# Four picked rows per body instead of three in the edge passes of layers 0 and 3, with a PSUM bank for the spread row

## The chip, the cores and the metric

The kernel runs on one NeuronCore of a Trainium2 chip. The metric is the device time of one launch in microseconds (us). Engines are named as in the profile: PE (TensorE), DVE (VectorE), ACT (ScalarE), POOL (GpSimd) and SP (SyncE, which here only issues DMAs).

## The reference

Four graph layers on 3,125 nodes of 128 features and 100,000 edges sorted by destination. Each layer normalises the nodes, makes a table with one row per node, and then sums, for each node, weighted rows of the sources of its edges:

```python
# layer 0 (one attention score per source, softmax over the edges of a node)
score = s[src]; ex = exp(score - seg_max[dst]); a = ex / denom[dst]
h_new = segment_sum(h[src] * a[:, None], dst)
# layer 1 (three heads, edge features), layer 2 (eight linear maps, normalised sum, no softmax)
# layer 3 (eight heads of 16)
s = leaky_relu(scores_src[src] + scores_tgt[tgt]); e = exp(s - max(s))
att = e / (denom + EPS)
out = segment_sum(p[src] * att[:, :, None], tgt)
```

What costs is the gather `table[src]` for 100,000 edges and the sum by destination, four times.

## The kernel before

One function, `row_pass(L, W)`, makes the edge pass of each layer L. The edges stand in 832 steps of 128. Two steps are a group, whose edges all go to one block of 128 nodes. Four steps are a hand (`HAND`), eight hands are a body (`BODY` = 32 steps), and there are 26 bodies. The 25 blocks of nodes have an accumulator `acc` in SBUF (the tile A1, which the trace calls A).

The program of each engine is written out by hand as a loop over 12 pairs of bodies (an even one, q = 0, and an odd one, q = 1) and two last bodies outside the loop. Within a body it goes through the hands h = 0 to 7, and every engine works its own list in order; only semaphores tie them.

- **Gathering.** The rows of a body lie in one of two halves of a ring (`gath` for even bodies, a part of A for odd ones). While the engines work on hand h of body i, POOL fetches the rows of hand h for body i + 2, one indirect DMA per step (L386), as soon as `rows_used` says that the old ones have been read. 
- **Picked rows.** The first `PN = PICKS[L]` steps of each body are not fetched by POOL. PE spreads the row of 128 source numbers over the partitions (`spread_row`, L963, into `spread_src`), DVE compares it with the 25 blocks of node numbers and so makes 25 one-hot matrices (`pick_hots_of`, L628), PE multiplies these with the table, kept in SBUF as three bf16 parts (`pick`, L986, 25 matmuls in a burst of 13 and a burst of 12, at two successive hands), and DVE adds the three parts into the ring (`keep_pick`, L645). Pick k has its bursts at hands 2k and 2k + 1. Picks are made in the 24 bodies of the loop.
- **The sum by destination.** A one-hot of the destinations per step (`hot`, L665 on DVE; in layer 3 `hot3`, L557 and L562 on ACT), a weighted row per step (L596 on ACT; in layer 3 L825 on DVE), four matmuls per hand (L1012), and two additions of a PSUM group to its block of `acc` (L855), each behind a register load of the block's number.
- **Scores.** The scores of body i + 1 are made in body i, at the hands in `stages`: in layer 0 from h = 1 (`score`, L689, which waits until all rows of body i + 1 have landed) to h = 6; in layer 3 at h = 3 (`score3`, with `read_dst`, L675), h = 4 and h = 5.
- **Destinations in layers 1 and 3.** At hands 6 and 7 PE makes two halves of the scores by destination (`spread_dst`, L914, groups of eight matmuls behind register loads, L910) in banks 6 and 7 for DVE's `read_dst`.

A few lines that the steps need:

```python
PICK_HANDS = HANDS // PN if PN else 0          # 2 for three picks and for four
for j in range(PN if h == 0 else 0, HAND):     # POOL, the steps that it fetches
if h == min(k * PICK_HANDS + PICK_BURSTS, HANDS - 1):
    keep_pick(i, q, k)                         # DVE
if picks and h % PICK_HANDS == 0 and h // PICK_HANDS < PN:
    spread_next(i, q, h)                       # PE
```

Of the kernel before, what the change touches and what calls it, by code (L numbers as in the profile page):

```python
# [24 lines left out]
P = 128  # L25
# [20 lines left out]
DEPTH = 2  # L46


PICKS = {0: 3, 1: 0, 2: 4, 3: 3}
AHEAD = {0: 64, 1: 0, 2: 12, 3: 16}  # L50
TILES = -(-E // P)
GROUPS_NEEDED = (TILES + NB - 1 + NB * (GROUP - 1)) // GROUP
# [11 lines left out]
def build_gnn(nc, x, src, dst, edge_attr, L0_mask, L0_W, L0_attn, L1_W, L1_We, L1_as, L1_ad, L1_ae,  # L64
              L1_gb, L1_lW, L1_lb, L1_g, L1_b, L2_W, L2_b, L2_Wd, L2_bd, L3_Wp, L3_Ws, L3_as, L3_at, out):
    ctx = ExitStack()
    with ctx:
# [5 lines left out]
        def sem(name):  # L73
            layer_sems.append(nc.alloc_semaphore(name))
            return layer_sems[-1]
# [74 lines left out]
        ps = ctx.enter_context(nc.psum_tensor("ps", [P, 8, 512], F32))  # L150
# [105 lines left out]
        def row_pass(L, W):  # L256
# [45 lines left out]
            if DW:  # L302
                dst_in = [sem(f"L{L}_dst_in{half}") for half in range(2)]
                dst_spread, dst_read = sem(f"L{L}_dst_spread"), sem(f"L{L}_dst_read")
# [4 lines left out]

            PN = PICKS[L]  # L310
            PICK_HANDS = HANDS // PN if PN else 0
            PICK_BURSTS = min(PICK_HANDS, 3)
            if PN:
                src_in = [sem(f"L{L}_src_in{q}") for q in range(2)]
                part_cut, part_left = sem(f"L{L}_part_cut"), sem(f"L{L}_part_left")
                pick_hot, picked, pick_kept = sem(f"L{L}_pick_hot"), sem(f"L{L}_picked"), sem(f"L{L}_pick_kept")
                pick_row = sem(f"L{L}_pick_row")
                rest = hs[:] if L == 2 else tab3 if L == 3 else tab[:, :, 0:width]
                chunks = ((0, 15), (15, NB)) if L == 0 else ((0, NB),)
                cuts = 3 * len(chunks)  # L320
                triple = A1[:, 3400:3400 + -(-NB * width * 3 // 2)].bitcast(BF16)[:, 0:NB * width * 3].rearrange("p (b j w) -> p b j w", j=3, w=width)
                pick_src = [a_edge[:].rearrange("p c h -> p (c h)")[0:1, q * PN * P:(q + 1) * PN * P] for q in range(2)]
                pick_home = {0: hs[:].rearrange("p b f -> p (b f)"), 2: A3[:, 3328:3328 + NP], 3: A3[:, 0:NP]}[L]
                pick_hots = [pick_home[:, j * NP // 2:(j + 1) * NP // 2].bitcast(BF16).rearrange("p (b e) -> p b e", e=P) for j in range(2)]
                pick_banks = (2, 3)
                spread_src = ps[:, 7 if L == 0 else 6, 0:P]

            def group_sums(h, g):

# [38 lines left out]
            with nc.Block() as block:  # L368
# [516 lines left out]
                def _(pe):  # L885
# [71 lines left out]
                    def spread_row(i, q, k):  # L957

                        if k == 0:
                            pe.wait_ge(src_in[q], (i + 2 - q) * 8)  # L960
                        if k or not isinstance(i, int):
                            pe.wait_ge(pick_hot, i * PN + k)
                        pe.matmul(spread_src, ones[0:1, :], pick_src[q][0:1, k * P:(k + 1) * P], start=True, stop=True).then_inc(pick_row, 1)  # L963

                    def spread_next(i, q, h):

                        k = h // PICK_HANDS
                        if L == 3 and h >= 4:
                            pe.wait_ge(dst_read, i + 2)
                        if k + 1 < PN:  # L970
                            spread_row(i, q, k + 1)
                        else:
                            spread_row(i + 1, 1 - q, 0)
# [17 lines left out]
                    def body(i, q, last):  # L991
                        for h in range(HANDS):
                            picks = PN and not isinstance(i, int)
                            if picks and h % PICK_HANDS == 0 and h // PICK_HANDS < PN:
                                spread_next(i, q, h)
                            pe.wait_ge(hot_ready, i * HANDS + h + 1)

                            pe.wait_ge(flushed, i * (HANDS * GPH) + (h + 1 + 2 * HANDS - DEPTH) * GPH)
                            if L == 2:
                                pe.wait_ge(rows_of[q][h], landed(i, q, h))  # L1000
                                if PN and h == 0:
                                    pe.wait_ge(pick_kept, (i + 1) * PN)
                            else:
                                pe.wait_ge(rows_used, i * HANDS + h + 1 + 2 * HANDS)
                            if L == 1:
                                pe.wait_ge(dve_rows, i * HANDS + h + 1 + 2 * HANDS)
                            if L == 3:
                                pe.wait_ge(extras_ready, i * HANDS + h + 1 + 2 * HANDS)
                            for j in range(HAND):
                                s = (h % SLOTS) * HAND + j  # L1010
                                rhs = ring[q][:, h * HAND + j, 0:D] if L == 2 else row_slots(s, 1)[0][1][:, 0, 0:W]
                                mm = pe.matmul(group_sums(h, j // GROUP), hots[s], rhs,  # L1012
                                               start=(j % GROUP == 0), stop=(j % GROUP == GROUP - 1))
                            mm.then_inc(multiplied, 1)
                            if h in stages[L] and not last:
                                stages[L][h](i + 1, 1 - q)
                            if picks:
                                pick(i, q, h)
                            if DW and h in (6, 7) and not isinstance(i, int):
                                spread_dst(i + 2, h - 6)  # L1020
# [160 lines left out]
        with nc.Block() as block:  # L1181
# [239 lines left out]
            def _(dve):  # L1421
# [149 lines left out]
                for c in range(NCH):  # L1571
                    dve.wait_ge(chunk_turned, c + 1)
                    dve.tensor_copy(WS[:, c * CH:(c + 1) * CH, 0:H1], ps[:, 2 + c % 2, 0:H1 * CH].rearrange("p (k s) -> p s k", k=H1)).then_inc(chunk_kept, 1)

        acc = row_pass(0, D + 5)


# [29 lines left out]
        with nc.Block() as block:  # L1607
# [41 lines left out]
            def _(pe):  # L1649
                turn_blocks(pe, hs, a1_norm, a1_turned, a1_kept)  # L1650
                pe.wait_ge(a1_kept, TG)
                node_products(pe, hT, U, 2 * H1, (a1_u, 1), a1_done, per_bank=NB)

        acc = row_pass(1, H1 * D + 2 * H1)


# [141 lines left out]
        with nc.Block() as block:  # L1798
# [60 lines left out]
            def _(pe):  # L1859
                pe.wait_ge(a2_in, 32)  # L1860
                turn_blocks(pe, hs, a2_norm, a2_turned, a2_kept)
                node_products(pe, hT, Wd, K2, (a2_kept, TG), a2_done, per_bank=NB)

        acc = row_pass(2, D)

        end_layer()
# [313 lines left out]
```

## Time and profile before

| | |
|---|---|
| median of 3 runs | 4506.03 us (4502.62 to 4512.47) |
| the profiled execution | 4521.52 us, of which the profile's span is 4519.7 us |
| POOL busy | 3019.1 us, 67% |
| PE busy | 3175.7 us, 70% |
| DVE busy | 3009.0 us, 67% |
| ACT busy | 1876.6 us, 42% |

The profiled execution took 4521.52 us, a little above the three timed ones. Busy shares are means over four passes with different mixes of work and the node stages between them. The pass of layer 0 stands at about 180 to 1125 us of the span, that of layer 1 ends by 2260 us, that of layer 2 runs until about 3400 us, and that of layer 3 from about 3530 us to the end of the trace. DMA_INDIRECT on POOL is the issue of one gather.

### The profile page before, as it was taken

Reading aid. Unit: us, or ns where it says so; the run is one execution under the profiler, and the core shown is the slowest. Engines: PE = TensorE matmul, PEld = TensorE weight load, DVE = VectorE, ACT = ScalarE, POOL = GpSimd, SP = SyncE. Lnnn points to the kernel's source line nnn. Section 1 sums busy time; section 2 is a strip of 40 time slices with the busy share of each in tenths; the row PEclk is TensorE's granted clock in tenths of the full one; section 3 lists DMA queues with packets and bytes.
Section 4 is the critical chain, followed back from the end, with each engine's and each line's share of the span. In section 5 each row is a group of like instructions: output and inputs, shape, how many; then the busy total and the mean of one; then the engine's idle time right before and its main releaser. Section 6 shows DMA issues by size and latency. Waiting matters only on the chain. (4 is left out here: it accounts for less than half of the span.)

```text
span 4519.7 us, 80555 instructions
## 1 busy us (share of the span) xinstructions
PE 3175.7 (70%) x16714; PEld 2096.2 (46%) x16715; DVE 3009.0 (67%) x8615; ACT 1876.6 (42%) x5456; POOL 3019.1 (67%) x3117
## 2 busy tenths in 40 slices
PE   6477777776267777777763877777756588787785
PEld 6355544545134343434442555555533355555554
DVE  3477777766556666666686777777735577767775
ACT  1255555555156566566661000000004455555555
POOL 4577777774477777777704777777751777777773
PEclk6588888887578888888885999999968688888886
DMA  6233343344223323323401222222230333333332
GB/s 146 78 111 110 110 110 110 112 113 91 70 73 83 82 73 82 83 71 81 79 5 45 53 53 54 53 53 53 53 38 26 89 84 83 83 83 88 86 85 39
DMA packets 164154, 347.72 MB, mean 77 GB/s; under 512 B 57474, under 2 KB 85180, under 8 KB 163425
## 3 DMA queue, kind: packets, MB, share of 16 engines
q0 software_dynamic: 99712, 209.49, 21.2%
q1 hardware_dynamic: 64096, 135.18, 9.2%
q14 instruction: 318, 2.61, 0.2%
q8 instruction: 28, 0.46, 0.0%
HBM read 305.32 MB, written 39.92 MB: 76 GB/s over the span
## 5 line engine op out<-in xcount | busy, mean ns | idle before, releaser
L386 POOL DMA_INDIRECT gath<-table,idx_ring x1416 | 1377.4, 973 | 466.4 <-issue 404.8
L386 POOL DMA_INDIRECT A<-table,idx_ring x1416 | 1361.9, 962 | 431.7 <-issue 397.8
L855 DVE TENSOR_TENSOR A<-A,ps 128x133 f32 (+3 forms) x1664 | 593.7, 357 | 829.6 <-PE ps L1012 343.1
L1012 PE MATMUL ps<-weighted,onehot 128*128 128x133 f32 (+2 forms) x4160 | 860.9, 358 | 177.8 <-DVE onehot L665 149.7
L986 PE MATMUL ps<-A 128*128 128x384 bf16 (+1 forms) x4200 | 827.3, 352 | 0.0
L1012 PEld LDWEIGHTS ps<-weighted,onehot 128*128 128x128 f32 x4160 | 656.3, 215 | 333.0 <-issue 188.9
L628 DVE TENSOR_TENSOR A<-ps,node_no 128x3200 bf16<-128x3200 f32 x170 | 592.2, 3483 | 44.2 <-PE ps L963 42.9
L986 PEld LDWEIGHTS ps<-A 128*128 128x128 bf16 x4200 | 434.4, 104 | 299.5 <-issue 76.1
L665 DVE TENSOR_SCALAR onehot<-iota_row,dst_step 128x128 f32<-128x128 f32 x2096 | 471.8, 297 | 72.8 <-issue 66.3
L253 POOL DMA_INDIRECT gath<-table,idx_step x128 | 135.5, 1059 | 468.6 <-DMA table<-hs 170.5
L578 ACT COPY idx_ring<-idx_step 128x32 int32 (+1 forms) x104 | 22.6, 218 | 927.5 <-DMA A<-table,idx_ring 424.9
L986 PE MATMUL ps<-A,hs 128*128 128x387 bf16 x1800 | 380.6, 369 | 11.0 <-DVE A L874 11.0
L1012 PE MATMUL ps<-a_edge,wbuf 128*128 128x390 f32 x624 | 317.9, 661 | 83.1 <-DVE A L855 73.4
L588 ACT COPY weighted<-weights 128x20 f32<-128x20 f32 (+2 forms) x520 | 109.4, 210 | 621.2 <-PE ps L1012 619.6
L596 ACT ACTIVATE weighted<-A,weights 128x128 f32<-128x128 f32 x936 | 289.9, 388 | 0.0
L596 ACT ACTIVATE weighted<-gath,weights 128x128 f32<-128x128 f32 x936 | 289.9, 388 | 0.0
L557 ACT ACTIVATE onehot<-iota_row,topped 128x128 f32<-128x128 f32 x832 | 264.9, 389 | 3.1
L986 PEld LDWEIGHTS ps<-A,hs 128*128 128x128 bf16 x1800 | 188.7, 109 | 156.2 <-issue 68.6
L628 DVE TENSOR_TENSOR hs<-ps,node_no 128x3200 bf16<-128x3200 f32 x73 | 254.2, 3482 | 0.9 <-PE ps L963 0.3
L1012 PEld LDWEIGHTS ps<-a_edge,wbuf 128*128 128x128 f32 x624 | 144.0, 246 | 194.7 <-issue 142.4
L963 PE MATMUL ps<-a_edge,ones 1*128 1x128 f32 x486 | 128.2, 346 | 122.5 <-DVE dst_vals L675 59.5
L1012 PE MATMUL ps<-A,onehot 128*128 128x128 f32 x832 | 123.6, 294 | 115.1 <-DMA A<-table,idx_ring 108.6
(399 smaller groups left out, 3973.1 us busy)
## 6 DMA issues: line engine op xcount, KB each, us to landing
A<-hot_rows SPq DMA_DIRECT2D x52, 512.0 KB, 3.7
dst_hi<-hot_rows SPq DMA_DIRECT2D x52, 512.0 KB, 3.6
gath<-table,idx_ring POOLq DMA_INDIRECT x1416
A<-table,idx_ring POOLq DMA_INDIRECT x1416
A<-dst_rows SPq DMA_DIRECT2D x26, 512.0 KB
dst_hi<-dst_rows SPq DMA_DIRECT2D x26, 512.0 KB
hot_rows<-A SPq DMA_DIRECT2D x26, 512.0 KB
hot_rows<-dst_hi SPq DMA_DIRECT2D x26, 512.0 KB
```

The source lines that it names most:

```text
L253: pool.indirect_dma_start(ring[q][:, r, 0:tables[L].shape[1]], None, tables[L], bass.IndirectOffsetOnAxis(ap=idx_step[:, s:s + 1], axis=0) ...
L386: pool.indirect_dma_start(ring[q][:, s, 0:width], None, table, bass.IndirectOffsetOnAxis(ap=idx_ring[:, q, s:s + 1], axis=0)).then_inc(row ...
L557: last = act.activation(onehot[:, slot + j, :], iota_row[:], ACT.Abs, scale=-1.0, bias=topped[:, s, 0:1])
L578: act.copy(idx_ring[:, q, :], idx_step[:, bass.ds(i * BODY + 2 * BODY, BODY)] if not isinstance(i, int) else idx_step[:, min(i + 2, BODIES ...
L588: act_last = act.copy(part[:, :, nmul:W], weights[:, q, first:first + part.shape[1], 0:W - nmul])
L596: act_last = act.activation(row_slots(slot + j, 1)[0][1][:, 0, k * D:(k + 1) * D], ring[q][:, s, 0:D], ACT.Copy, scale=weights[:, q, s, k: ...
L628: dve.tensor_tensor(pick_hots[(q * PN + k) % 2], row, node_no[:].unsqueeze(2).broadcast_to([P, NB, P]), ALU.is_equal).then_inc(pick_hot, 1)
L665: last = dve.tensor_scalar(hots[(h % SLOTS) * HAND + j], iota_row[:], col, None, ALU.is_equal)
L855: dve.tensor_tensor(a, a, group_sums(h, g), ALU.add).then_inc(flushed, 1)
L963: pe.matmul(spread_src, ones[0:1, :], pick_src[q][0:1, k * P:(k + 1) * P], start=True, stop=True).then_inc(pick_row, 1)
L986: mm = pe.matmul(ps[:, pick_banks[(q * PN + k) % 2], 0:3 * width], pick_hots[(q * PN + k) % 2][:, b, :], triple[:, b, :, :].rearrange("p j ...
L1012: mm = pe.matmul(group_sums(h, j // GROUP), hots[s], rhs, start=(j % GROUP == 0), stop=(j % GROUP == GROUP - 1))
```

## The change

`PICKS` becomes 4 for layers 0 and 3 (layer 2 has 4 already, layer 1 none). `spread_src` moves to bank 4 in all three layers that pick (it was in bank 7 in layer 0 and in bank 6 in layers 2 and 3). In layer 3 bank 6 also takes the first half of the scores by destination, and PE's wait before a spread row at hands 4 and later, until DVE had read these, goes.

```diff
-PICKS = {0: 3, 1: 0, 2: 4, 3: 3}
+PICKS = {0: 4, 1: 0, 2: 4, 3: 4}
...
-                spread_src = ps[:, 7 if L == 0 else 6, 0:P]
+                spread_src = ps[:, 4, 0:P]
...
                     def spread_next(i, q, h):
 
                         k = h // PICK_HANDS
-                        if L == 3 and h >= 4:
-                            pe.wait_ge(dst_read, i + 2)
                         if k + 1 < PN:
```

On POOL, a body of layer 0 or 3 now has 28 indirect DMAs instead of 29. The piece of POOL's program at the start of an even body of layer 0, as a difference:

```order
 L379 ISA [waits L0_idx_copied]
-L386 DMA gath<-table,idx_ring 128x129 [waits L0_rows_used]
-L379 REGISTER_ALU
+L379 REGISTER_ALU [waits L0_rows_used]
 L386 DMA gath<-table,idx_ring 128x129 [waits L0_rows_used]
 L386 DMA gath<-table,idx_ring 128x129 x3
```

The single row of hand 0 is gone, and the four rows of hand 1 come first.

On DVE, two pieces are added to each body of layer 0. The piece at hand 6 of an even body, between the one-hots of the next hand (L665) and the block number for the first addition (L812):

```order
 L665 ISA
 L665 TENSOR_SCALAR onehot<-iota_row,dst_step 128x128
+L624 ISA
+L628 TENSOR_TENSOR hs<-ps,node_no 128x3200
 L812 ISA
 L812 TENSOR_LOAD blk_reg
```

A comparison that makes 25 one-hots now stands at hand 6 too (it stood at hands 0, 2 and 4), and a fourth L645 follows the additions of hand 7.

On PE, in layer 3, from hand 5 to the destinations of hand 6 of an odd body. Before:

```order
L951 MATMUL ps<-top_row,ones 128x2
L986 MATMUL ps<-A 128x408 x12
L996 REGISTER_ALU
L998 REGISTER_ALU
L1004 REGISTER_ALU
L1012 MATMUL ps<-weighted,onehot 128x136 x4
L895 ISA
L910 ISA
L910 TENSOR_LOAD blk_reg
```

and now (the lines of the matmuls are two lower, since two lines of the file went):

```order
L949 MATMUL ps<-top_row,ones 128x2
L984 MATMUL ps<-A 128x408 x12
L960 ISA
L962 REGISTER_ALU
L963 MATMUL ps<-a_edge,ones 128x128
L994 REGISTER_ALU
L996 REGISTER_ALU
L1002 REGISTER_ALU
L1010 MATMUL ps<-weighted,onehot 128x136 x4
L981 REGISTER_ALU
L984 MATMUL ps<-A 128x408 x13
L895 ISA
```

The spread row and a burst of 13 matmuls now stand ahead of the destinations of hand 6, and a burst of 12 stands likewise ahead of those of hand 7.

## Rows read from the trace of the kernel before

**Rows 1.** Windows: length, busy us of PE, PEld, DVE, ACT, POOL, clock, DMA share, GB/s

```profile
541.10:614.50 73.40, 55.02 (x310) 36.98 (x310) 52.46 (x151) 38.28 (x95) 55.72 (x59) 0.87 0.41 112
2900.40:2970.40 70.00, 53.61 (x341) 36.29 (x342) 52.81 (x112) 0.43 (x2) 52.94 (x56) 0.99 0.20 53
3719.50:3792.30 72.80, 59.47 (x360) 41.14 (x360) 52.14 (x130) 41.80 (x106) 55.43 (x58) 0.84 0.32 84
```

**Rows 2.** POOL in order of time: start, us, instruction, idle before; a body of layer 2

```profile
2900.43 0.94 POOL L386 DMA_INDIRECT A<-table,idx_ring  x1 [0.30 <-DVE A L855]
...
2935.44 0.94 POOL L386 DMA_INDIRECT gath<-table,idx_ring  x1 [0.30 <-issue]
```

**Rows 3.** Layer 0, line L689 (score), and what its engine waited for

```profile
L689 DVE COPY topped<-gath x13: 183/246/302, 176.2 to 1055.7; 128x32 f32<-128x32 f32 x13
...
  issue: 7.1, 24
  DMA A<-table,idx_ring: 3.6, 1
```

**Rows 4.** Waits of POOL in layer 0, first from 184 to 300, then 300 to 900

```profile
POOL gath L386 <- ACT weighted L596: 28.8, 4, 21.8
...
POOL gath L386 <- ACT weighted L596: 4.6, 13, 1.0
```

**Rows 5.** Layer 3, waits of DVE from 3600 to 4300: us, times, longest

```profile
DVE A L855 <- PE ps L1012: 59.0, 57, 2.6
...
DVE dst_vals L675 <- DMA gath<-table,idx_ring: 9.5, 9, 1.3
```

**Rows 6.** Layer 3, line L675 (read_dst) from 3600 to 4430

```profile
L675 DVE TENSOR_REDUCE dst_vals<-ps x23: 956/958/959, 3608.6 to 4421.0; 128x256 f32<-128x768 f32 x23
```

**Rows 7.** DVE in order of time, layer 0: hands 4 and 6, and hand 6 again

```profile
587.93 0.85 DVE L665 TENSOR_SCALAR onehot<-iota_row,dst_step 128x128 f32<-128x128 f32 x4
588.70 3.48 DVE L628 TENSOR_TENSOR hs<-ps,node_no 128x3200 bf16<-128x3200 f32 x1
...
592.73 0.55 DVE L645 TENSOR_REDUCE gath<-ps 128x129 f32<-128x387 f32 x1
...
597.10 1.01 DVE L665 TENSOR_SCALAR onehot<-iota_row,dst_step 128x128 f32<-128x128 f32 x4
...
599.91 0.56 DVE L645 TENSOR_REDUCE gath<-ps 128x129 f32<-128x387 f32 x1
...
632.50 0.86 DVE L665 TENSOR_SCALAR onehot<-iota_row,dst_step 128x128 f32<-128x128 f32 x4
...
636.21 0.56 DVE L645 TENSOR_REDUCE A<-ps 128x129 f32<-128x387 f32 x1
```

**Rows 8.** PE in order of time, layer 3, hand 4 of a body to hand 0

```profile
3720.66 0.48 PE L963 MATMUL ps<-a_edge,ones 1*128 1x128 f32 x2 [1.59 <-DVE dst_vals L675]
...
3722.52 0.27 PE L947 MATMUL ps<-ident,last_max 128*1 128x128 f32 x1 [0.26 <-DVE last_max L767]
...
3722.66 4.09 PE L986 MATMUL ps<-A 128*128 128x408 bf16 x13
...
3728.57 2.25 PE L986 MATMUL ps<-A 128*128 128x408 bf16 x12
...
3730.65 1.09 PE L1012 MATMUL ps<-weighted,onehot 128*128 128x136 f32 x8
...
3736.20 0.63 PE L914 MATMUL ps<-A,dst_hi 128*128 x8 [0.79 <-issue]
...
3738.98 0.79 PE L963 MATMUL ps<-a_edge,ones 1*128 1x128 f32 x2
```

**Rows 9.** DVE in order of time, layer 3: hands 0 and 1, next body's hand 0

```profile
3739.81 3.49 DVE L628 TENSOR_TENSOR A<-ps,node_no 128x3200 bf16<-128x3200 f32 x1 [2.14 <-PE ps L963]
...
3745.98 0.30 DVE L855 TENSOR_TENSOR A<-A,ps 128x136 f32 x1 [1.23 <-PE ps L1012]
...
3776.67 0.90 DVE L825 TENSOR_TENSOR weighted<-gath,weights 128x128 f32<-128x128 f32 x4 [3.01 <-issue]
```

## The prediction

> **What bounds the kernel now.** I read the windows first, two bodies of each picking pass. POOL, PE and DVE lie close together in all three: in layer 0 POOL is busy 55.7 of 73.4 us, PE 55.0 and DVE 52.5; in layer 3 PE leads with 59.5 of 72.8 [rows 1]. Shares alone settle nothing here, so I went on to the order of time of POOL. Each gather takes 0.94 us and the next starts 0.30 later, so one step costs POOL 1.25 us, and the 28 of a body of layer 2 cost 2935.44 - 2900.43 = 35.0 us [rows 2]. That is POOL's full rate: idle time of 0.30 between issues is its own. With 29 steps POOL needs at least 36.25 us per body; in the stretch of layer 0 it issued 59 in 73.4 us, which is that rate [rows 1].
>
> The two passes that change run near that figure, and the question is whether POOL sets it. In layer 0 the scores of even bodies start from 176.2 to 1055.7 us, 24 bodies apart, so a body takes 36.65 us [rows 3]. DVE's score is the one place where the pass waits for gathered rows, and there it waited for a DMA once in 26 times, for 3.6 us; the other idle pieces are issue time of 0.3 us each [rows 3]. Up to then, then, the rows of layer 0 were always there. In the other direction POOL did wait for the rows to be read: 28.8 us in four waits at the start, when the ring was full, and thirteen times more from 300 to 900 us, once for 1.0 us [rows 4]. So layer 0 is set by what consumes the rows, with POOL only some tenths of a us per body behind. What consumes them: ACT weighs the rows, but is busy only 38.3 of 73.4 us, PE is idle 9 us per body [rows 1], and DVE's list, read in order of time, has hardly a hole that is not a register load or a gap between dependent instructions. The stretch around hand 6 stands for it [rows 7].
>
> Layer 3 is the other way round, by little. From 3608.6 to 4421.0 us there are 22 bodies of 36.9 us [rows 6], and DVE waits for the landing of a gather (9.5 us in 9 waits over 19 bodies, even side alone) [rows 5]. So POOL sets the pass, but with the other engines only some half us per body faster. And there DVE waits for PE: 59.0 us before L855, 3.1 per body [rows 5]. PE is the busiest engine of the pass [rows 1], and between hand 6 and the next body's hand 0 it never rests except for its register loads: from the matmuls of hand 6 at 3730.65 to the spread row at 3738.98 are 8.3 us, which hold two hands of matmuls and both halves of the destinations [rows 8]. DVE stands before L628 for 2.14 us until that spread row is there, and waits 1.23 more at the next hand [rows 9].
>
> **The change part by part.** POOL loses one gather per body: 1.25 us [rows 2], 24 bodies, two passes, 60 us in all if POOL set both.
>
> A fourth pick costs DVE one L628 of 3.48 us and one L645 of 0.56 [rows 7]. The L628 lands at hand 6. What it adds there can be read off hand 4, which has it already: from the first one-hot to L645 are 592.73 - 587.93 = 4.80 us with an L628 between; at hand 6 without it 599.91 - 597.10 = 2.81 in an even body and 636.21 - 632.50 = 3.71 in an odd one, where more idle time lies before the additions [rows 7]. The register loads of the two additions hide behind the long comparison, so the L628 adds 2.0 or 1.1 us, not 3.5. With 0.55 for the L645 at hand 7, layer 0 gets 2.55 and 1.65 us longer, 2.1 on average, and nothing takes it off, since DVE waits for hardly anyone. 24 bodies: +50 us. The 3.6 us of the last score's wait go largely away, since POOL is then well ahead: -3. Bounds for layer 0: not below 1.1 per body (+26), and at most the full 3.48 + 0.56 (+97).
>
> PE in layer 0 gets 25 matmuls in two bursts. At full clock a burst of 12 takes 2.25 us, as layer 3 shows [rows 8], and PE there has 9.2 idle us per body (18.4 in two [rows 1]) in which it waits for what DVE makes, so I put it at nothing. Its cover is that idle time; without it it would cost the 4.5 us itself.
>
> In layer 3 the same pick goes where PE has no slack. Ahead of the spread row that DVE waits for now stand another spread row (0.4 to 0.5 us) and two bursts (2.25 each), 4.9 us; the register load before the destinations of hand 7, 0.79 us of idle time, hides behind the new burst, and the awaited spread row runs at full clock (0.48 instead of 0.79) [rows 8]. That leaves 3.6 to 3.8 us by which L628 of hand 0 is late. DVE's own additions at hands 6 and 7 (4 us) run beside this. Of these 3.6 us the present wait of 1.23 at hand 1 gives back about 0.8 [rows 9] (0.4 of it is a register load) and the wait for landed rows about 0.5 [rows 5], so an even-side body gets 2.3 us longer. In every second body DVE has a hole of 3.01 us at the loop's turn [rows 9] and no wait at hand 1 as long, so only some 0.6 come back: 3.0. Mean 2.65. The clock adds a doubt: it is granted at 0.84 here, between the 1.2 and the 2.4 GHz level, and a burst of 13 at the low level takes 4.09 us instead of about 2.25 [rows 1, 8]. If one burst in five falls there, it costs 0.35 more. I take 3.0: +72 us. From below, layer 3 cannot get faster than POOL's new 35.0 plus the half us that it loses now, 1.25 per body (-30 us). From above, nothing is given back and both bursts run at the low clock: 4.9 + 3.6 = 8.5, but DVE's four us lie beside it, so 7 (+168).
>
> The wait for `dst_read` that goes is worth nothing by itself. PE stood 1.59 us before the spread row of hand 4 [rows 8], but the same score also holds the transpose of `last_max` (L947), four matmuls later, and there PE stood 0.26 us more for DVE [rows 8]. DVE does not finish the score earlier for the wait that is gone; PE only stands before L947 instead, with the spread row and the four matmuls done ahead. Its gain is bounded by that 1.59 us per body, 38 us, if PE set the whole cycle. The new bank in layers 0 and 2 moves a destination that no one else uses at that time: nothing, and layers 1 and 2 are as before. SP's load of source numbers, one row longer, waits until hand 4 instead of hand 2 and is wanted a body and a half later: nothing.
>
> Sum: 50 - 3 + 72 = +119 us. Against its own time, the profiled execution would go from 4521.5 to 4640. It stood 15.5 above the median of 4506.03, to which I add the same 119: 4625 us.
>
> **A rule against it.** By occupancy the rows of layer 0 put POOL first, 55.7 us against 52.5 of DVE [rows 1]. The Trainium skill, page "Perfetto Trace Analysis", section "Identifying the Most-Contended Engine", says that the engine with the highest occupancy is the bottleneck and should be relieved first. By it, taking a gather from POOL and giving DVE a comparison would pay, 1.25 us per body, -30 us in layer 0 instead of my +47. The trace speaks against it, with one DMA wait in 26 scores [rows 3]; but POOL and DVE are close enough that I leave it a chance.
>
> **The rivals.**
> 1. POOL sets both passes, the other work is hidden: -60 us, 4446. For it: POOL at its full rate almost everywhere, and 36.65 is close to 36.25 [rows 2, 3]. Against it: the ring was full at the start and POOL waited [rows 4], and DVE then went no slower. It decides if DVE can take 2.1 us more within 35.5. This is the other side of no change.
> 2. Layer 0 as forecast, but layer 3 stays with POOL, since the now busier PE keeps its full clock throughout, as in layer 2 with four picks (0.99 [rows 1]), and the low stretch that it has now (0.84) gives back what the bursts cost: +47 - 30 = +17, 4523.
> 3. Nothing hides: layer 0 at the full 4 us per body (+94), and layer 3 at the low clock, +168 at most, say +130: 4730. It takes an added wait at hand 7, where the fourth L645 needs a burst of the same hand; in the first three picks it comes a hand later.
>
> **How the numbers follow.** The forecast has 0.72, rival 1 0.09, rival 2 0.09, rival 3 0.10. The forecast's own range is +40 to +190 (the bounds of 1.1 to 4 us in layer 0, 0.6 to 4.5 in layer 3): 4546 to 4696. The range that I give, 4540 to 4700, leaves out rivals 1 and 3 and nearly all of rival 2, some 2 in 10. By over 0.2% (9 us, about what a measurement of this kernel can tell from none): faster 0.10, same 0.03, slower 0.87.
>
> **What would show it.** In the trace of the changed kernel: 28 gathers per body in layers 0 and 3, and POOL waiting for ACT in most bodies of layer 0 and for DVE in layer 3, more than 0.30 us at a time; scores of layer 0 some 38.7 us apart and of layer 3 39 to 40; from the one-hots of hand 6 to L645 4.8 us; no DMA wait before L675; DVE's L628 of hand 0 in layer 3 waiting for the spread row, and PE dense from hand 5 to it; layers 1 and 2 within a us or two. I would be wrong if the scores in layer 0 came less than 36 us apart, or if DVE still waited for landed rows in layer 3.

## The result, and the profile after

The changed kernel takes 4612.57 us (median of 4 runs, 4606.91 to 4621.25) against 4509.07 us (4 runs, 4502.62 to 4512.47) of the kernel before, run beside it: ratio 1.0224, 95% interval 1.0209 to 1.024. It is 103 us slower, where 119 were forecast. Its profiled execution took 4621.25 us with a span of 4619.5 us, 99.8 more than before.

The first table is worked out from the starts of the scores (L689 in layer 0, L675 in layers 1 and 3): the mean over 22 bodies, the bodies with and without the loop's turn on DVE apart, and the pass from the first score to the last.

| profile | layer 0: mean (turn / other) | pass | layer 1: pass | layer 3: mean (turn / other) | pass |
|---|---|---|---|---|---|
| before | 36.73 (38.11 / 35.36) | 913.1 | 1042.0 | 36.93 (36.81 / 37.05) | 934.1 |
| after | 39.35 (40.80 / 37.89) | 973.6 | 1030.2 | 40.14 (42.27 / 38.02) | 994.5 |

So layers 0 and 3 lost 60.5 and 60.4 us, layer 1 won 11.8, and the rest (setup, layer 2, the node stages) won another 9. In layer 3 the pass grew by less than the bodies: 3.21 us in each of 22 bodies are 70.6, but the last interval between two scores fell from 43.6 to 33.2 us. Before, the last score of layer 3 waited for POOL's last rows; after, it did not (start, us, instruction, idle before and its end):

```profile
4464.58 0.96 DVE L675 TENSOR_REDUCE dst_vals<-ps 128x256 f32<-128x768 f32 x1 [12.21 <-DMA A<-table,idx_ring]
```

```profile
4564.62 0.96 DVE L675 TENSOR_REDUCE dst_vals<-ps 128x256 f32<-128x768 f32 x1 [0.20 <-issue]
```

Two bodies each of layers 0, 2 and 3 after, in the columns of [rows 1]:

```profile
580.37:659.80 79.43, 61.86 (x366) 41.42 (x364) 61.13 (x160) 39.45 (x99) 54.15 (x58) 0.90 0.37 103
2940.00:3010.00 70.00, 54.85 (x344) 36.88 (x344) 51.41 (x108) 0.44 (x2) 52.98 (x56) 0.98 0.20 53
3991.00:4072.00 81.00, 66.89 (x414) 43.81 (x413) 60.00 (x134) 41.83 (x106) 54.79 (x57) 0.90 0.30 79
```

PE has 6.8 and 7.4 busy us more in a pair of bodies of layers 0 and 3, DVE 8.7 and 7.9, POOL 1.6 and 0.6 less. The scores of layer 0 answer to [rows 3]; these are min, median and max of the duration in ns, the first and last start, and what DVE waited for:

```profile
L689 DVE COPY topped<-gath x13: 183/190/384, 173.6 to 1113.4; 128x32 f32<-128x32 f32 x13
...
  DMA A<-table,idx_ring: 0.4, 1
```

1113.4 - 173.6 = 939.8 us in 24 bodies are 39.2 per body. POOL's waits in layer 0 from 300 to 1000 us answer to [rows 4], the first lines from 3600 to 4300 us are those of layer 3 (total us, times, longest):

```profile
POOL gath L386 <- ACT weighted L596: 52.2, 38, 5.1
POOL A L386 <- ACT weighted L596: 42.7, 39, 3.8
```

```profile
POOL gath L386 <- DVE weighted L825: 60.9, 14, 10.2
```

POOL now waits for its consumers in both passes: in layer 0 for up to 5.1 us at a time, where the longest such wait before was 1.0 us [rows 4]. DVE in layer 0 at hand 6, once in a body with the loop's turn and once without, answers to [rows 7] (start, us, instruction, idle before and its end):

```profile
580.37 1.06 DVE L665 TENSOR_SCALAR onehot<-iota_row,dst_step 128x128 f32<-128x128 f32 x4
581.34 3.48 DVE L628 TENSOR_TENSOR hs<-ps,node_no 128x3200 bf16<-128x3200 f32 x1
584.75 0.71 DVE L855 TENSOR_TENSOR A<-A,ps 128x133 f32 x2
585.38 0.56 DVE L645 TENSOR_REDUCE A<-ps 128x129 f32<-128x387 f32 x1
...
592.15 0.87 DVE L665 TENSOR_SCALAR onehot<-iota_row,dst_step 128x128 f32<-128x128 f32 x4 [2.51 <-issue]
...
620.39 1.03 DVE L665 TENSOR_SCALAR onehot<-iota_row,dst_step 128x128 f32<-128x128 f32 x4
...
625.37 0.56 DVE L645 TENSOR_REDUCE gath<-ps 128x129 f32<-128x387 f32 x1
```

From the one-hots to L645 are 5.01 and 4.98 us, with the register loads hidden behind L628 (the two L855 follow it at once). DVE in layer 3 answers to [rows 5, 9]. Its waits from 3600 to 4300 us:

```profile
DVE A L855 <- PE ps L1010: 40.2, 25, 2.6
DVE weighted L825 <- issue: 29.3, 13, 3.0
DVE A L628 <- PE ps L963: 15.6, 21, 1.6
...
DVE A L645 <- PE ps L984: 7.3, 8, 1.6
...
DVE gath L645 <- PE ps L984: 6.7, 9, 1.5
```

The waits for landed rows are gone from the pass. In order of time, around the loop's turn at 3992 us, and around the end of a body without it at 4033 us:

```profile
3992.34 0.58 DVE L645 TENSOR_REDUCE A<-ps 128x136 f32<-128x408 f32 x1 [0.29 <-PE ps L984]
3995.81 0.69 DVE L825 TENSOR_TENSOR weighted<-gath,weights 128x128 f32<-128x128 f32 x3 [2.89 <-issue]
3998.64 0.29 DVE L825 TENSOR_TENSOR weighted<-gath,weights 128x128 f32<-128x128 f32 x1 [2.13 <-issue]
3998.84 3.48 DVE L628 TENSOR_TENSOR A<-ps,node_no 128x3200 bf16<-128x3200 f32 x1
...
4033.12 0.58 DVE L645 TENSOR_REDUCE gath<-ps 128x136 f32<-128x408 f32 x1 [0.65 <-PE ps L984]
...
4035.41 3.49 DVE L628 TENSOR_TENSOR A<-ps,node_no 128x3200 bf16<-128x3200 f32 x1 [0.91 <-PE ps L963]
...
4041.58 0.30 DVE L855 TENSOR_TENSOR A<-A,ps 128x136 f32 x1 [1.23 <-PE ps L1010]
```

The fourth L645 waits for the burst of its own hand, and L628 for the spread row. At the turn there are now two holes (stretches in which DVE stands idle and waits for nothing that the profile shows, put down to issue): 2.89 us before the first L825, as before the change, and then, new, 2.13 us between the third and the fourth. PE at the end of that other body answers to [rows 8]:

```profile
4024.16 1.19 PE L1010 MATMUL ps<-weighted,onehot 128*128 128x136 f32 x8
4025.20 2.40 PE L984 MATMUL ps<-A 128*128 128x408 bf16 x13
4027.44 0.35 PE L914 MATMUL ps<-A 128*128 x8
4029.00 0.64 PE L914 MATMUL ps<-A 128*128 x8 [1.22 <-issue]
...
4030.85 2.23 PE L984 MATMUL ps<-A 128*128 128x408 bf16 x12
4032.92 0.35 PE L914 MATMUL ps<-A,dst_hi 128*128 x8
4034.32 0.65 PE L914 MATMUL ps<-A,dst_hi 128*128 x8 [1.05 <-issue]
4034.89 0.48 PE L963 MATMUL ps<-a_edge,ones 1*128 1x128 f32 x2
```

From the matmuls of hand 6 to the awaited spread row are now 4034.89 - 4024.16 = 10.73 us.

### The profile page after: what moved, and what is told of

It reads as the page before. It is cut to its first block and busy times, and to the rows that moved or that the text cites. A ratio compares the mean times of both kernels' runs of the same rounds, so it can differ in the third digit from the quotient of the medians.

```text
span 4619.5 us, 83339 instructions
## 1 busy us (share of the span) xinstructions
PE 3329.3 (72%) x18010; PEld 2160.0 (47%) x18011; DVE 3191.7 (69%) x8711; ACT 1876.7 (41%) x5456; POOL 2955.7 (64%) x3069
## 5 line engine op out<-in xcount | busy, mean ns | idle before, releaser
L386 POOL DMA_INDIRECT gath<-table,idx_ring x1392 | 1345.6, 967 | 592.4 <-issue 390.3
L855 DVE TENSOR_TENSOR A<-A,ps 128x133 f32 (+3 forms) x1664 | 592.7, 356 | 761.7 <-PE ps L1010 327.4
L1010 PE MATMUL ps<-weighted,onehot 128*128 128x133 f32 (+2 forms) x4160 | 823.0, 345 | 186.0 <-DVE onehot L665 126.1
L984 PE MATMUL ps<-A 128*128 128x384 bf16 (+1 forms) x4800 | 952.6, 353 | 0.0
L1010 PEld LDWEIGHTS ps<-weighted,onehot 128*128 128x128 f32 x4160 | 616.8, 204 | 344.1 <-issue 152.6
L628 DVE TENSOR_TENSOR A<-ps,node_no 128x3200 bf16<-128x3200 f32 x194 | 675.7, 3483 | 34.2 <-PE ps L963 33.3
L984 PEld LDWEIGHTS ps<-A 128*128 128x128 bf16 x4800 | 495.0, 104 | 347.1 <-issue 91.1
L665 DVE TENSOR_SCALAR onehot<-iota_row,dst_step 128x128 f32<-128x128 f32 x2096 | 474.4, 297 | 68.7 <-issue 61.3
L984 PE MATMUL ps<-A,hs 128*128 128x387 bf16 x2400 | 467.6, 348 | 11.0 <-DVE A L874 11.0
L628 DVE TENSOR_TENSOR hs<-ps,node_no 128x3200 bf16<-128x3200 f32 x97 | 337.7, 3482 | 4.6 <-PE ps L963 4.6
L984 PEld LDWEIGHTS ps<-A,hs 128*128 128x128 bf16 x2400 | 240.1, 104 | 178.2 <-issue 47.7
L1010 PE MATMUL ps<-gath,onehot 128*128 128x128 f32 x832 | 124.1, 295 | 98.7 <-DMA gath<-table,idx_ring 57.7
```

What stands on the lines that cost most here:

```text
L386: pool.indirect_dma_start(ring[q][:, s, 0:width], None, table, bass.IndirectOffsetOnAxis(ap=idx_ring[:, q, s:s + 1], axis=0)).then_inc(row ...
L628: dve.tensor_tensor(pick_hots[(q * PN + k) % 2], row, node_no[:].unsqueeze(2).broadcast_to([P, NB, P]), ALU.is_equal).then_inc(pick_hot, 1)
L665: last = dve.tensor_scalar(hots[(h % SLOTS) * HAND + j], iota_row[:], col, None, ALU.is_equal)
L855: dve.tensor_tensor(a, a, group_sums(h, g), ALU.add).then_inc(flushed, 1)
L984: mm = pe.matmul(ps[:, pick_banks[(q * PN + k) % 2], 0:3 * width], pick_hots[(q * PN + k) % 2][:, b, :], triple[:, b, :, :].rearrange("p j ...
L1010: mm = pe.matmul(group_sums(h, j // GROUP), hots[s], rhs, start=(j % GROUP == 0), stop=(j % GROUP == GROUP - 1))
```

## The experiments

Theory: layer 0 is set by DVE's list and pays for the comparison, layer 3 by PE and DVE together. Against it stand rival 1 (POOL), rival 2 (layer 3 alone with POOL) and, after the first four experiments, the idea that part of the loss is no work at all but comes from where the loop stands in DVE's program. Ratios are against the kernel before, run beside each experiment.

### Each part alone, and the gather alone

```diff
-PICKS = {0: 4, 1: 0, 2: 4, 3: 4}
+PICKS = {0: 4, 1: 0, 2: 4, 3: 3}      # e1_l0_four
+PICKS = {0: 3, 1: 0, 2: 4, 3: 4}      # e2_l3_four
+PICKS = {0: 3, 1: 0, 2: 4, 3: 3}      # e3_bank_only, e4_gather_less
...
-for j in range(PN if h == 0 else 0, HAND):
+for j in range(HAND if h == 0 and PN else 0, HAND):      # e4_gather_less, POOL
```

> Four picks in layer 0 alone (layer 3 keeps three), spread row in bank 4, no wait for dst_read. Theory (each pass pays for itself: in layer 0 DVE's own list sets the body, which the fourth pick lengthens by 2.4 us): the scores of layer 0 stand 39.3 us apart on average as with both, and the kernel takes about +57 us over before, ratio 1.0125. Rival (part of the loss comes from a coupling, or from the spread row's bank): ratio below 1.008 or above 1.017.

e1: 4563.31 us, ratio 1.0096 (1.0079 to 1.0112), some 44 us over before where 57 were expected. Layer 0 goes to 39.30 us per body and its pass to 973.4 us, as in the changed kernel: its loss is all its own. The pass of layer 1 was 1034.0 us, 8 shorter than before, with its code untouched. Layer 3, untouched too, took 37.59 us per body instead of 36.93, with 38.93 in the turn bodies, and yet its pass only 3 us more, since its last score waited 1.16 us for rows and not 12.21.

> Four picks in layer 3 alone (layer 0 keeps three). Theory: the body of layer 3 goes from 36.9 to about 40.1 us, and the kernel takes what is left of the 103 us of both, +46 to +60, ratio 1.010 to 1.013. Rival (layer 3 stays with POOL): at or below before.

e2: 4552.22 us, 1.0079 (1.0059 to 1.0099): +34 to +36 us, half of the 72 forecast for layer 3, and below the 46 to 60 expected here. Layer 3 ran at 39.09 (40.13 / 38.06), a full us per body below the 40.14 that the same code of layer 3 shows when layer 0 makes four picks too.

> Three picks in layers 0 and 3 as before, only the spread row in bank 4 and PE's wait for dst_read gone. Theory (the wait only moves to the transpose of last_max, and POOL sets layer 3 anyway): within 0.2% of before; PE waits before L947 instead of before the spread row of hand 4. Rival (the removed wait is worth its 1.59 us per body): up to -38 us, ratio 0.992.

e3: 4518.52 us, 1.0006 (0.9995 to 1.0017): the bank and the wait are worth nothing. PE's waits in layer 3 from 3600 to 4300 us, before and then with the bank alone:

```profile
PE ps L963 <- DVE dst_vals L675: 40.6, 19, 2.8
```

```profile
PE ps L947 <- DVE last_max L767: 43.7, 19, 3.1
```

The wait moved from the spread row to the transpose, as the prediction had it.

> The bank-only kernel, with POOL fetching 28 rows per body in layers 0 and 3 but still three picks: step 3 of each body keeps the rows fetched at the start, so the fourth row set of hand 0 is never renewed. This is POOL's part of the change alone. Theory (layer 0 is set by DVE, layer 3 by POOL with half a us of room): layer 0 gains at most 0.3 us per body, layer 3 about 0.6; together -10 to -25 us, ratio 0.995 to 0.998. Rival (POOL sets both passes and the loss comes only later): -60 us, ratio 0.987.

e4: This kernel leaves out one of POOL's 29 gathers per body in layers 0 and 3, that of step 3 (one row set of 32 keeps old data), and lowers the count of landed rows that is waited for to match. 4492.03 us, 0.9948 (0.9931 to 0.9964), 23 us less than before by the ratio and 27 by the medians: layer 0's pass 908.6, 4 less than with the bank alone, layer 3's 908.2, 25 less. The edit also takes two register instructions out of DVE's loop in layer 0 (504 instead of 506) and so moves layer 3's loop by two, but layer 3 has a single hole at the turn, as before (29.6 us in 10 turns from 3600 to 4300 us, against 29.8 in 10). POOL alone was thus worth 23 to 27 us, nearly all in layer 3, not the 60 of rival 1.

The two parts do not add up: 1.0096 and 1.0079 make 1.0175, not 1.0224, and layer 3 changed where nothing of its work had. With four picks in layer 0 one turn of its loop has 517 instructions of DVE in the trace instead of 506, so in DVE's program every later loop starts eleven instructions later. (The expectations below say eight. The eight writes added below are thus not the same shift, and that turns out to be of use.)

### The fourth pick's work cut, and eight instructions of nothing

```diff
-for b in range(burst * n, min(burst * n + n, NB)):
+short = k == 3 and L != 2        # e5_short_bursts: the first and last matmul stay
+for b in (range(burst, 1) if short and burst == 0 else (NB - 1,) if short else range(burst * n, min(burst * n + n, NB))):
...
+nb = 1 if k == 3 and L != 2 else NB      # e6_short_compare: 1 block of 25
...
+if L == 3:                       # e10_bank_pad8 on e3, e11_after_pad8 on the changed kernel, ahead of the loop
+    for j in range(8):
+        dve.memset(shifted[:, j, 0:1], 0.0)
```

> The changed kernel with the fourth pick's bursts cut to one matmul in layers 0 and 3 (24 of its 25 matmuls left out; its comparison, spread row and sum of parts stay). Theory (layer 0 is set by DVE's list, layer 3 after the change by DVE and PE in turn): layer 0 stays within 0.3 us of 39.35 per body; layer 3, where DVE still waits some 4 us per body for PE, gets 1.5 to 2.5 us per body shorter, so -36 to -60 us in all against the changed kernel, 4555 to 4580. Rival (PE's bursts set both passes): also layer 0 some 2 us per body shorter, 4510 to 4530. Rival (DVE alone in layer 3 too): no change.

e5: This kernel leaves out 23 of the 25 matmuls of the fourth pick, and not 24 as the expectation says; the first and the last stay, one at each hand. 4585.59 us, 1.015 (1.0128 to 1.0172): 27 us below the changed kernel by the medians and 33 by the ratios, less than the 36 to 60 expected. Layer 0 fell by 0.2, to 39.16, layer 3 fell to 38.33.

> The changed kernel with the fourth pick's comparison cut to one block of 25 in layers 0 and 3 (96% of its 3.48 us left out; bursts and the rest stay). Theory: layer 0 goes back by 2.0 to 2.5 us per body, to about 37.0; layer 3 by 1 to 2 us, PE's bursts still in the way; -75 to -105 us against the changed kernel, 4505 to 4540. Rival (PE sets layer 3): layer 3 stays at 40.1, 4550 to 4565.

e6: 24 of the 25 blocks of the fourth comparison are left out. 4545.48 us, 1.0062 (1.0045 to 1.0079), 67 us below the changed kernel by the medians and 73 by the ratios (75 to 105 were expected). Layer 0 fell to 37.30 us, by 2.05, and layer 3 to 38.63, by 1.5. In layer 0 DVE's 3.4 us of comparison are thus worth 2.05 and PE's bursts 0.2; in layer 3 the bursts are worth 1.8 and the comparison 1.5, of 3.2 that the change costs there, so both engines set it.

> The bank-only kernel with three picks, and eight small writes to an unused tile on DVE ahead of the loop of layer 3, which move that loop by eight instructions, as the longer loop of layer 0 did in the changed kernel. Theory (a second hole at the loop's turn, between the third and fourth L825, comes from where the loop stands in DVE's program): the hole of 1.6 to 2.9 us once per pair of bodies appears, layer 3 goes from 36.9 to about 37.6 per body, +5 to +16 us. Rival (the hole comes from something that the fourth pick in layer 0 leaves behind, or from chance): no hole, within 0.2% of the bank-only kernel.

e10: 4520.2 us, 1.0005 (0.9994 to 1.0016), where 5 to 16 us more were expected. Layer 3 ran at 37.63 (38.85 / 36.40), which is e1's 37.59, with three picks in layer 0. The turn in DVE's order of time shows two holes:

```profile
3925.00 0.92 DVE L828 TENSOR_TENSOR weighted<-gath,weights 128x128 f32<-128x128 f32 x4 [3.59 <-issue]
3928.59 3.49 DVE L628 TENSOR_TENSOR A<-ps,node_no 128x3200 bf16<-128x3200 f32 x1 [2.67 <-issue]
```

In the changed kernel the second hole comes before the fifth instruction after the loop's branch (an instruction of registers and three L825 lie ahead), and so it does in e1; here it comes before the eighth, L628. The loop starts three instructions earlier in DVE's program than there (eight of shift instead of eleven), and the hole comes three later in the loop: it keeps its place in the program. The pass grew by 4 us only and the time by nothing. With three picks DVE reaches the last score before POOL's last rows do, and stood there for 11.6 us with the bank alone; here it stands 0.56 us, so the holes take time in which it would have waited.

> The changed kernel with the same eight small writes ahead of layer 3. Theory: the second hole moves eight instructions ahead, into or before the hole that the loop's turn has anyway, and disappears between L825 and L825; the odd bodies of layer 3 fall from 42.3 to about 40.1 us as with four picks in layer 3 alone, -15 to -25 us against the changed kernel, about 4590. Rival (placement is not the cause): within 0.2% of the changed kernel.

e11: 4594.12 us, 1.0172 (1.0151 to 1.0193), 23 us less than the changed kernel by the ratios and 18 by the medians, with all its work done. The second hole is gone:

```profile
3980.72 0.90 DVE L828 TENSOR_TENSOR weighted<-gath,weights 128x128 f32<-128x128 f32 x4 [2.72 <-issue]
3981.54 3.48 DVE L628 TENSOR_TENSOR A<-ps,node_no 128x3200 bf16<-128x3200 f32 x1
```

Layer 3 takes 39.02 (40.14 / 37.90) and its pass 968.0: e2's figures to within 3 us. Eight instructions that do nothing take back what e1 and e2 left unexplained.

### Other shapes of the same pick

```diff
-PICK_BURSTS = min(PICK_HANDS, 3)
+PICK_BURSTS = 1 if L == 3 else min(PICK_HANDS, 3)      # e7, four picks in layer 3 alone
-PICKS = {0: 3, 1: 0, 2: 4, 3: 3}
+PICKS = {0: 3, 1: 0, 2: 5, 3: 3}      # e8, POOL fetches 27 in layer 2
+PICKS = {0: 2, 1: 0, 2: 4, 3: 2}      # e9, POOL fetches 30 in layers 0 and 3
```

In e8 the ranges of POOL's gathers and the counts that are waited for follow the fifth pick (not shown). In e9 each pick has its matmuls in bursts of nine over three hands.

> Four picks in layer 3, three in layer 0, as in the run with four picks in layer 3 alone, but in layer 3 each pick's 25 matmuls stand in one hand (its first) instead of 13 and 12 in two, so that DVE's sum at hand 7 finds its burst done a hand earlier. Theory (the waits of 0.3 to 2.3 us at hand 7 ahead of the loop's turn are part of the loss): layer 3 gets 0.5 to 1.5 us per body shorter than its 39.1 there, 4515 to 4540. Rival (the bursts only delay the next hand's sums by as much): within 5 us of 4552.

e7: 4622.79 us, 1.023 (1.0212 to 1.0247), 70 us above e2; the expectation missed. The waits of L645 at hand 7 went, but 25 matmuls in one piece stand ahead of the next hand's own, and DVE pays in every body. In e2 and then here, 3600 to 4300 us:

```profile
DVE A L855 <- PE ps L1010: 32.4, 23, 2.5
```

```profile
DVE A L855 <- PE ps L1010: 104.3, 50, 4.1
```

> The bank-only kernel with five picks in layer 2 (POOL fetches 27 rows; each pick has its 25 matmuls in one hand), three in layers 0 and 3. Theory (a pick pays only where POOL sets the pass by more than the pick costs the other engines): layer 2 is set by POOL at 35.0 us, while DVE waits there for PE, and PE for landings, some 4 us per body; its fifth pick costs DVE 2 to 2.5 us, so the body falls to 33.8 to 34.5 us, -12 to -30 us over before. Rival (the fifth pick turns layer 2 as the fourth turned layer 0): same or slower.

e8: 4537.48 us, 1.0041 (1.0025 to 1.0057), slower, where a gain had been expected. POOL issued the gathers of a body of layer 2 in 33.7 to 34.0 us for its first eleven bodies and then in 36 to 38: what consumes the rows sets it. PE's waits there for landed rows, 81.7 and 48.3 us before, are gone. Which part of the fifth pick costs what was not taken apart. DVE's waits for the spread row, 2450 to 3300 us:

```profile
DVE A L628 <- PE ps L963: 31.4, 63, 3.2
```

> Two picks in layers 0 and 3 (POOL fetches 30 rows; bursts of nine over three hands), layer 2 with four. Theory (with two POOL sets both passes, at 30 times 1.25 = 37.5 us plus the few tenths lost now): layer 0 at 37.7 to 38.0, layer 3 at 37.9 to 38.3, +45 to +65 us in all over before. Rival (DVE's list still sets layer 0, now 2 us shorter): layer 0 at 34.6, and a gain there.

e9: 4563.02 us, 1.0103 (1.0084 to 1.0121), +44 to +47 us where 45 to 65 were expected. Layer 3 took 38.17, layer 0 37.41, a little less than expected, and now waited for landed rows (300 to 1000 us; before it was one wait in 26 scores):

```profile
DVE topped L689 <- DMA gath<-table,idx_ring: 37.3, 9, 5.0
DVE topped L689 <- DMA A<-table,idx_ring: 15.2, 8, 2.8
```

Of two, three and four picks, three is the best for both layers: with two POOL is the bound, with four DVE and PE are.

### The same eight instructions ahead of layer 1

```diff
+if L == 1:                       # on e3_bank_only, ahead of the loop
+    for j in range(8):
+        dve.memset(shifted[:, j, 0:1], 0.0)
```

> Three picks as before, with the spread row in bank 4, and eight small writes of DVE to an unused corner of the tile shifted ahead of the loop of layer 1, so that this loop and the one of layer 3 start eight instructions later in DVE's program, as they do when layer 0 makes four picks. Nothing is left out. The pass of layer 1 took 1042 us before and 1048.6 with the bank alone, and 1029 to 1035 us in every kernel with four picks in layer 0. Theory A, placement in DVE's program does it: the pass of layer 1 takes 1030 to 1038 us here, layer 3's mean body goes to about 37.6 as with the same shift by itself, with the pass of layer 3 at most 4 us longer, and the total is 4 to 12 us below the bank alone (ratio 0.997 to 0.9995). Theory B, the shorter layer 1 comes from something else that layer 0 leaves behind: layer 1 stays at 1042 to 1049 us and the total at the bank alone's.

e12: 4507.07 us (4502.28 to 4511.21) against 4521.15, 0.9967 (0.9955 to 0.9979), 14 us less, slightly more than theory A had expected. Theory A holds: layer 1's pass took 1032.9 us, and layer 3's mean body 37.57 at 2.5 us more for the pass. In the kernels whose loop of layer 1 is not moved (before, e2, e3, e7, e8, e10) this pass takes 1042.0 to 1048.6 us; with the loop moved by eight (e12) or eleven (changed kernel, e1, e5, e6, e11) it takes 1029.1 to 1035.1. By the ratios e12 is the fastest kernel here that does all the work, and the change in it is eight writes of nothing. In layer 1, from 1400 to 2200 us, first the bank alone and then with the writes (lines three higher), DVE's holes and PE's wait:

```profile
DVE a_edge L822 <- issue: 40.0, 17, 2.9
```

```profile
PE ps L1010 <- DVE A L855: 71.5, 23, 6.4
```

```profile
DVE a_edge L825 <- issue: 13.2, 5, 3.0
```

```profile
PE ps L1013 <- DVE A L858: 33.0, 21, 4.3
```

The holes before the weighted rows of layer 1 fall from 40.0 to 13.2 us, and PE's wait behind them from 71.5 to 33.0.

## Why the prediction was right, and where it was not

**What sets layer 0: right.** DVE's list sets it. The gather less alone gave 4 us in the pass (e4), the comparison less gave 2.05 per body (e6), the bursts 0.2 (e5), and POOL waited for ACT in 77 gathers from 300 to 1000 us, for 94.9 us. The Trainium skill's rule of "Perfetto Trace Analysis", section "Identifying the Most-Contended Engine", that the engine with the highest occupancy is the bottleneck, does not hold here: POOL had 55.7 us against DVE's 52.5 [rows 1], and relieving POOL alone gave 4 us, not 30.

**The body without the turn: right.** 2.55 us were forecast, 37.89 - 35.36 = 2.53 came, and the stretch to L645 takes 4.98 us where 4.8 were said.

**The body with the turn: the term was mis-sized.** 1.65 was forecast, 40.80 - 38.11 = 2.69 came. The term used 3.71 us for a hand 6 without L628 [rows 7]. DVE's order of time before the change shows what was in it:

```profile
635.07 0.29 DVE L855 TENSOR_TENSOR A<-A,ps 128x133 f32 x1 [1.71 <-PE ps L1012]
```

and its waits from 300 to 1000 us say how often that is so:

```profile
DVE A L855 <- PE ps L1012: 1.7, 1, 1.7
```

One body in 19. By all bodies from 300 to 1000 us, hand 6 took 4.07 us from one-hots to one-hots in a turn body and 3.97 in the other, and 6.51 and 6.13 now, so L628 adds 2.4 and 2.2. The 0.56 of L645 comes on top, and the hole at the turn itself became shorter, 2.6 us instead of 3.1 on average. One body read in order of time had stood for twelve. With 2.6 in all 24 bodies the sum for layer 0 would have been 62 - 3 = +59, and +60.5 was measured. Its last wait fell from 3.6 to 0.4 us, the -3 of the sum.

**Layer 3: the sum near, its terms not.** 3.0 us per body and +72 were forecast, 3.2 and +60.4 came. The pick itself costs 39.09 - 36.93 = 2.16 us per body and 36 us in the pass (e2; with e11's hole taken away, 34). The other 24 us are the second hole at the loop's turn, which no step of the prediction had; e11 takes it away and gives back 26.5 in the pass. Both figures for the pass hold a term that the prediction counted in layer 0 alone: the last score's wait for rows, here 12.21 us, goes, and the last interval becomes 10 to 11 us shorter. So in e2 2.16 us in 22 bodies are 47.5 us, of which 36 are left.

Of the pick's own terms, 3.0 for a turn body compares with 40.13 - 36.81 = 3.3 (e2), but 2.3 for the other with 38.06 - 37.05 = 1.0. The awaited spread row was to come 3.6 to 3.8 us later; from the matmuls of hand 6 it went from 8.33 [rows 8] to 10.73 us, and a spread row of 0.4 stands ahead, so 2.8. The register load before the destinations of hand 7 hid behind the burst, as forecast: its 0.79 us are gone. The loads between the two groups of a hand became shorter too, which the prediction had not counted: 1.47 and 1.59 us before (hands 6 and 7), 1.22 and 1.05 after.

```profile
3733.40 0.64 PE L914 MATMUL ps<-A 128*128 x8 [1.47 <-issue]
...
3738.42 0.63 PE L914 MATMUL ps<-A,dst_hi 128*128 x8 [1.59 <-issue]
```

From 3600 to 4300 us PE's idle time before L914 fell from 70.5 to 32.4 us, from 3.7 to 1.9 per body. That even these 2.8 us do not fall whole on DVE is the step that failed. Its waits before L855 fell from 59.0 us in 19 bodies [rows 5] to 40.2 in 17.4, from 3.1 to 2.3 per body, the 0.8 given back. But its waits for the spread row, which were

```profile
DVE A L628 <- PE ps L963: 23.3, 28, 2.1
```

or 1.2 us per body before, went to 15.6, or 0.9, rather than up. PE came later by 2.8, and DVE, with its own comparison and addition of 4 us, by as much. How the rest divides between the two engines stays open.

The clock was not lower, 0.90 in the window against 0.84 [rows 1], and the fourth pick's burst of 13 took 2.40 us in every body. Its burst of 12 did meet the low level, in 8 bodies of 24: there it took 2.9 to 3.5 us instead of 2.23, at a granted clock of 0.63 to 0.76, for example

```profile
4070.97 3.53 PE L984 MATMUL ps<-A 128*128 128x408 bf16 x12
```

Spread over all 24 bodies that is 0.34 us each, the size of the 0.35 that the prediction added.

**The wait and the bank: right**, nothing by e3, with the wait moved to L947 as said.

**Layers 1 and 2 as before: wrong for layer 1.** Its pass took 11.8 us less. That was taken as nothing because its code is unchanged, but its place in DVE's program is not. e12 makes the same difference, 1032.9 against 1042.0 us before and 1048.6 with the bank alone, with the picks left as they were. So two passes changed with where their loops stand: layer 1 was credited 12 us and layer 3 charged 24.

**The total is near in part by luck.** Against the forecast layer 0 cost 13 us more and layer 3 some 12 less, where 24 us of a hole that was not foreseen stand beside work that was priced at 72 and cost 36. Layer 1 and the rest gave back 21 that were not counted. What was foreseen is that the change costs time and what sets layer 0; the nearness of 119 to 103 proves no more than that.

**The rivals.** Rival 1 falls by e4: 23 to 27 us, not 60. Rival 2 falls by e2, where layer 3 alone cost 36 us and POOL waited for DVE. Rival 3's mechanism exists, small: L645 of hand 7 waits for its burst in 17 bodies, 14.0 us in 700, or 0.8 per body, and where the burst is moved out of that hand (e7) it costs more elsewhere. The full price of layer 0, 4 us per body, did not come. (The upper end of the prediction's own range, 4 and 4.5 us in 24 bodies, makes +204 and not +190; nothing hangs on it.)

**The place itself.** What the profile shows is idle time put down to issue, 2.5 to 4.2 us at a loop's turn in layers 0 and 3, with a second one of 1.6 to 2.9 us some instructions on in some layouts of the program. Eight instructions ahead of the loop bring it (e10) or take it away (e11), and it keeps its place in DVE's program: with the loop of layer 3 moved by eleven (changed kernel, e1), ten (e8, whose loop of layer 2 has 426 instructions instead of 416) and eight (e10, e12), the hole comes before the fifth, the sixth and the eighth instruction after the branch. Shift and number make 16 each time. With no shift the sixteenth instruction comes after the start of L628, whose 3.48 us can cover such a hole; that this is why the kernel before has no second one is argued, not shown. That it is the fetching of instructions is not shown by any row: the trace has no record of a fetch. The Trainium skill, "Runtime: NRT & Kernel Launch", section "Instruction fetch mechanics", says that a taken branch whose target is outside the window of pages held forces a fetch before execution goes on; a second hole that comes soon after the loop's branch, at one place of the program wherever the loop starts, agrees with it. Which other shifts bring the second hole was not worked out.

## What to carry to other kernels

A comparison that hides two register loads costs less than its duration, but read what it adds over all bodies, not in one: a wait that stands in one body in 19 made a term of 2.6 us into 1.65 here. When a change grows an early loop of a program that engines run in order, look at each later loop as well, and compare the idle time at its turn, since its place moved with nothing else. And a pass that looks set by one engine can be bound by the next with no room between, so try both neighbours of a setting (here two, three and four picks) before trusting a slope.

## What the runs showed of the hardware that was not expected

The start of an untouched loop in DVE's program was worth 9 to 16 us in layer 1 (1042.0 and 1048.6 against 1032.9) and 27 in layer 3 with four picks (994.5 against 968.0), but only 2 to 4 with three, where the last score waits for POOL's rows anyway. The loop's turn left DVE idle for 2.5 to 2.7 us in layer 0 after the change and for 2.8 to 3.3 before. Of PE's register loads ahead of the destinations the one right behind a burst of matmuls left no idle time (0.79 us without the burst), while those between two groups of eight small matmuls still stand with 1.05 and 1.22 us.
